# Pad stores on two queues, a wide product moved into the expert table, and eight more constant products at the start

### What is the reference?

```python
def ffn(hidden, router_w, expert_gate, expert_up, expert_down, shared_gate, shared_up, shared_down):
    x = hidden.reshape(-1, d)
    logits = jnp.einsum('td,ed->te', x, router_w)
    top_idx = jnp.argmax(logits, axis=-1)
    score = jax.nn.sigmoid(jnp.max(logits, axis=-1))
    onehot = jax.nn.one_hot(top_idx, n_experts, dtype=x.dtype)
    xs = x * score[:, None]
    g = jnp.einsum('td,edf->etf', xs, expert_gate)
    u = jnp.einsum('td,edf->etf', xs, expert_up)
    eo = jnp.einsum('etf,efd->etd', silu(g) * u, expert_down)
    moe_out = jnp.einsum('te,etd->td', onehot, eo)
    sh = silu(x @ shared_gate) * (x @ shared_up) @ shared_down
    return (moe_out + sh).reshape(seq, bs, d)

x = x + tanh(g_xattn[0]) * attention(ctx, ctx, layernorm(x))   # softmax over 1601 rows
x = x + tanh(g_ffn[0]) * ffn(layernorm(x))
```

### Which lines change?

SyncE keeps the pads of experts 0 to 3; ScalarE loads the counts of experts 4 to 7 and issues their pads on its own queue, between the silus of shared groups 2 and 3. On VectorE the second wide product of group 2 goes between two halves of the table, and both wide products of group 3 go ahead of adding group 1's shared result. On TensorE eight constant products of 128 columns stand ahead of the first turn.

```diff
@@ sync
             sp.wait_ge(S["table_ready"], 1)
-            filled = [sp.alloc_register(f"filled{e}") for e in range(E)]
-            sp.load(filled, count_i[0:1, 0:E])
-            for e in range(E):
+            filled = [sp.alloc_register(f"filled{e}") for e in range(E // 2)]
+            sp.load(filled, count_i[0:1, 0:E // 2])
+            for e in range(E // 2):
                 n = sp.snap(filled[e], min_val=0, max_val=NT * 128)
                 sp.dma_start(sorted_x[bass.ds(n + e * REGION * 128, 128), :], empty[:, e, :]).then_inc(S["pads_stored"], 16)
             sp.wait_ge(S["table_ready"], 3)
@@ scalar
             wide_silu(2, 0)
             exp_top(B - 1, 1)
             wide_silu(2, 1)
+            act.wait_ge(S["table_ready"], 1)
+            filled = [act.alloc_register(f"filled{e}") for e in range(E // 2, E)]
+            act.load(filled, count_i[0:1, E // 2:E])
+            for e in range(E // 2, E):
+                n = act.snap(filled[e - E // 2], min_val=0, max_val=NT * 128)
+                act.dma_start(sorted_x[bass.ds(n + e * REGION * 128, 128), :], empty[:, e, :]).then_inc(S["pads_stored"], 16)
             for g in range(3, FIRST + 1):
                 wide_silu(g, 0)
                 wide_silu(g, 1)
@@ vector
             sum_tiles()
             wide_hidden(2, 0)
             find_experts()
+            wide_hidden(2, 1)
             sum_before()
             find_tiles()
-            wide_hidden(2, 1)
+            wide_hidden(3, 0)
+            wide_hidden(3, 1)
             add_shared(1)
-            for g in range(3, FIRST + 1):
-                wide_hidden(g, 0)
-                wide_hidden(g, 1)
+            wide_hidden(FIRST, 0)
+            wide_hidden(FIRST, 1)
@@ tensor
             pe.wait_ge(S["matrix_ready"], 3)
+            idle(ps_s, FILL)
             turn_x(0)
             idle(ps_s, FILL)
             pe.wait_ge(S["fold_ready"], 2)
```

### Where does the old version spend its time?

One profiled execution on the slowest core, in us unless ns is written; L12 is line 12 of the kernel. 1 busy time (PEld: TensorE's weight loads), 2 busy tenths in 40 slices (PEclk: granted clock), 3 DMA queues, 4 the chain that ended last, 5 costly groups with the idle time before them and its releaser, 6 DMA issues.

```text
span 346.2 us, 8797 instructions
## 1 busy us (share of the span) xinstructions
PE 332.5 (96%) x2320; PEld 297.1 (86%) x2321; DVE 255.9 (74%) x774; ACT 198.0 (57%) x512; POOL 172.5 (50%) x310
## 2 busy tenths in 40 slices
PE   6989999999999999999999999999989999999993
PEld 6878899998998998989989999988768888888883
DVE  2586877878889878888798787874686666676356
ACT  3354755767759658668586574576223555555320
POOL 6332032375665755756557524336730565656641
PEclk9999999999999999999999999999999999999999
DMA  6990614517347165173371551301422322322176
GB/s 202 305 297 6 193 34 157 184 69 237 101 138 227 45 197 181 54 235 96 139 216 54 172 166 41 113 0 34 136 78 53 85 80 81 89 84 76 47 269 224
DMA packets 45612, 44.98 MB, mean 130 GB/s; under 512 B 3088, under 2 KB 40096, under 8 KB 45584
## 3 DMA queue, kind: packets, MB, share of 16 engines
q1 hardware_dynamic: 43312, 39.97, 37.3%
q0 software_dynamic: 2272, 4.67, 4.1%
HBM read 36.87 MB, written 7.76 MB: 129 GB/s over the span
## 4 chain that ended last, share of the span: by engine, by line
PE 84%; DVE 7%; issue 3%; POOL 2%; ACT 2%; DMA 1%; DVEq 0%; POOLq 0%; ACTq 0%
PE ps_o L1171 25%; PE ps_s L1135 23%; PE ps_s L1422 5%; PE ps_s L1392 3%; PE ps_s L1394 3%; PE ps_s L1393 3%; PE ps_q L1126 2%; PE ps_s L1407 2%; PE ps_s L1239 2%; PE ps_o L1185 2%; PE ps_q L1215 2%; PE ps_q L1148 2%; DVE probs_t_all L790 2%; PE ps_s L1221 1%; PE ps_s L1223 1%
## 5 line engine op out<-in xcount | busy, mean ns | idle before, releaser
L1171 PE MATMUL ps_o<-ctx_rows_all,probs_t_all 128*128 128x129 f32 (+1 forms) x832 | 100.3, 274 | 0.0
L1171 PEld LDWEIGHTS ps_o<-ctx_rows_all,probs_t_all 128*128 128x128 f32 (+1 forms) x832 | 98.1, 191 | 1.6
L1135 PE MATMUL ps_s<-q_t,ctx_raw 128*128 128x256 f32 x384 | 95.4, 380 | 0.4 <-DVE probs_t_all L790 0.4
L1135 PEld LDWEIGHTS ps_s<-q_t,ctx_raw 128*128 128x128 f32 x384 | 68.4, 190 | 7.6 <-issue 0.6
L573 ACT ACTIVATE probs_t_all<-probs_t_all 128x512 f32<-128x512 f32 x96 | 59.2, 623 | 2.9 <-DVE probs_t_all L790 2.9
L790 DVE TENSOR_TENSOR probs_t_all<-ps_s,less_max 128x512 f32<-128x512 f32 x96 | 58.7, 675 | 0.0
L530 POOL DMA_INDIRECT token_y<-y_sorted,numbers x39 | 37.7, 967 | 35.6 <-DVE y_sorted L1071 18.9
L482 POOL DMA_INDIRECT sorted_x<-xs,row_new x32 | 33.1, 1035 | 40.5 <-DVE row_new L859 34.6
L760 DVE TENSOR_TENSOR tops<-ps_s,tops 128x512 f32<-128x512 f32 x64 | 43.8, 685 | 3.9 <-PE ps_s L1135 1.6
L722 ACT ACTIVATE ctx_raw<-ps_s 128x256 f32<-128x256 f32 x39 | 15.0, 384 | 29.0 <-PE ps_s L1394 29.0
L584 ACT ACTIVATE spread_max<-ident,neg_max 128x128 fp32r<-128x128 f32 x32 | 11.1, 394 | 35.0 <-DVE neg_max L780 35.0
(11 more groups left out here) (170 smaller groups left out, 654.0 us busy)
## 6 DMA issues: line engine op xcount, KB each, us to landing
ctx_raw<-ctx_t SPq DMA_DIRECT2D x16, 800.5 KB, 6.0
ctx_rows_all<-ctx_n SPq DMA_DIRECT2D x16, 768.0 KB
x_sorted<-sorted_x SPq DMA_DIRECT2D x39, 64.5 KB
w_raw<-expert_gu SPq DMA_DIRECT2D x8, 256.0 KB, 4.2
probs_t_all<-token_y SPq DMA_DIRECT2D x4, 512.0 KB, 4.9
out<-X SPq DMA_DIRECT2D x7, 256.0 KB, 2.4
X<-x SPq DMA_DIRECT2D x1, 1536.0 KB, 9.1
token_y<-y_sorted,numbers POOLq DMA_INDIRECT x39, 2.2
```

Source lines behind the costliest of these rows:

```text
L1135: last = pe.matmul(ps_s[:, c * T * 128:(c + 1) * T * 128], ctx_raw[par][:, c * 128:(c + 1) * 128], q_t[par][:, :], start=True, stop=True)
L1171: last = pe.matmul(ps_o[:, t * A:(t + 1) * A], probs_t[par][0:n, c, t, :], ctx_rows[par][0:n, c, :], start=(c == 0), stop=(c == KC - 1))
```

### How fast was the old version?

| What | Before |
|---|---|
| median of 3 runs | 347.44 us (347.04 to 347.61) |
| profiled execution, its own time | 348.02 us |
| its span in the profile | 346.2 us |
| TensorE (PE) busy | 332.5 us, 96% |
| VectorE (DVE) busy | 255.9 us, 74% |
| ScalarE (ACT) busy | 198.0 us, 57% |
| GpSimd (POOL) busy | 172.5 us, 50% |
| chain that ended last: TensorE's share | 84% |

### What did the forecast say?

TensorE was taken to bound the kernel, with the change acting where it waits. About 1.2 us gained at the table, with 0.3 lost or 0.9 gained at the start, gave 346.1 us, between 344.9 and 347.4.

### Did it help?

Faster: a run takes 0.73% less time than it did.

The change took the kernel from 347.46 us to 344.65 us (median of four runs each, 344.52 to 345.63 after): the ratio is 0.9927, 95% interval 0.9907 to 0.9947. It is faster by 2.8 us. Timed again with more runs it came to 343.94 us against 346.93 us, ratio 0.9916 (0.9898 to 0.9934).

What follows compares the result with a forecast made beforehand.

Steps and rivals of the forecast that it cites:

- The clock: First batch: closing TensorE's 0.57 us gap lets the clock rise about 3 us earlier, some 0.9 us net; about even odds.
- 0.2 + 0.5 + 0.4 - 0.27: First batch: savings on turn, query and both fills at half cost, less the turn's 0.27 us later start.
- The wide product: Group 3's second, moved to about 253.0: delays the table 0.69 us, removes TensorE's 1.62 us stall, first sorted tile 2 us sooner.
- The pads: Before the tile loads: four per queue end near 253.5, not eight in 4.13 us; first load about 257.6 instead of 258.95.
- way to a slower end: Scatters, not pads, hold the tile loads, pad issues delay silus about 0.7 us, products only cost: 348.4 us; slower 0.08.
- The sum: Whole kernel: -1.2 us around the table, with +0.3 or -0.9 at the start, so -0.9 or -2.1 us.
- 0.3 us lost to the products: First batch: without an earlier clock rise, the eight products end at 7.79 and the turn starts 0.27 us later.
- the smaller of two gains: Into the sorted tiles: of TensorE's some 2 us and the earlier loads, the smaller counts, about 1.2 us.

### Why was the prediction right in direction and short in size?

**The main cause.** Most of the 2.8 us comes from the way into the sorted tiles, and most of the rest from the end of the kernel. Before, TensorE stood 1.62 us behind a wide product that VectorE did only after the whole expert table, and the first expert product started 13.54 us after the counts for that table were ready. The new vector order takes that stall away, and the split pads let the sorted tiles be there when TensorE comes:

| Vector order | Pads | Counts to first expert product, us | TensorE standing on the way, us |
|---|---|---|---|
| old | one queue (the kernel before; with the eight products alone) | 13.54; 13.54 | 1.62; 1.62 |
| old | two queues | 13.43 | 1.52 |
| new | one queue | 12.96 | 0.78 |
| new | two queues (second profile of the change; without the eight products; with twelve increments added to SyncE) | 11.71; 11.79; 12.03 | none |
| new | two queues, first profile of the change | 13.05 | 0.94 |

In the first profile of the change the last scatter landed late and held the tile loads. At the end, the last of the output comes 2.6 us after the first of the last two stores is issued, not 3.4, since SyncE's shorter program has no instruction fetch there. The change without the eight constant products has only these two gains, 1.75 and 0.73 us in its profile, and took 344.74 us, ratio 0.9930, which is 2.4 us. What the products add to that in time, the runs do not show. In the first profile of the change, 1.0 us of the 3.3 between the two spans lies between the first expert product and the last stores, where nothing was changed; the profiled execution of the kernel before, at 348.02 us, was itself 0.6 to 1.0 us above its medians (347.46 and 346.99), and every other profile is 0.5 to 1.0 us shorter there.

**The clock.** The forecast gave even odds to a higher clock once the 0.57 us gap ahead of the first turn was closed, and 0.9 us for it (its terms, 0.2 + 0.5 + 0.4 - 0.27, give 0.83). In all six profiles of kernels with the eight products the turn runs at 2.4 GHz (its records last 0.39 to 0.44 us, against 0.66 at 1.2 GHz without the products), and scores start between 9.72 and 9.87; in both without them they start at 10.59 and 10.71. By the record of the granted clock the high level begins at 6.16 to 7.57 us in the six and at 10.95 and 11.30 in the two (ahead of these moments there is no record; that the level there is 1.2 GHz is read from the products, one every 0.107 us against 0.055 behind them). That the products cause the earlier rise is likely and not shown: in one of the six, the change in its second profile, it came at 6.16, before the first of them at 6.43, and in another, with the old vector order, at 6.66, 0.02 us after the first began. The Trainium skill (TensorE: Matmul & The Clock Gate, "What's actually happening") says that activity releases the throttle. Work in place of the 0.57 us gap fits that; where the rise came ahead of the eight products, TensorE had run the constant products at the start and the weight fold. The Trainium skill (TensorE: Matmul & The Clock Gate, "What you observe") also says that the moment of the rise differs from run to run. The trace agrees: in two executions of the changed kernel it came at 7.34 and 6.16. Only one or two executions of a kernel were profiled, so how often the clock rises early without the products stays open.

What came too easily was that this gain reaches the end. With the products alone the kernel took 346.43 us against 346.99, ratio 0.9994 (0.9977 to 1.001), and without them the change took 344.74 us, against 344.65 and 343.94 with them. In the profiles about 1 us is still there when the expert products start (262.73 against 263.72 with the products alone). What the timed runs lose of it is open; in one execution of the change it was given back where the tile loads waited for a late scatter.

**The wide product.** The forecast said that moving it into the table removes a 1.62 us stall and brings TensorE to the first sorted tile some 2 us sooner. With the split pads it does: without the constant products, so from the same start, the tile was turned at 260.02 instead of 261.80. With the old order put back the stall was there again (1.52 us), the tile was turned at 260.63 though its load had gone out at 256.75, and the kernel took 345.68 us, ratio 0.9965 against 0.9916 to 0.9927 with it. So beside the split pads it is worth 1.3 to 1.7 us.

**The pads.** The forecast put the first tile load at 257.6 once the pads were split, without the effect of the clock, and had the table (ready at 256.4) and 1.1 us for a register load set it. In the change without the eight products it left at 257.72, but that the figure met is luck: the table was ready at 256.09, SyncE had its registers and began to wait about 0.4 us later, and the last scatter, which the forecast had only in its way to a slower end, held it another 1.0 us. Counted from the moment the counts are ready, the load left after 8.5 to 8.8 us in the three executions with eight pads on SyncE, and after 7.4 to 7.7 us in four of five with split pads; in the fifth, the first profile of the change, the scatter landed 5.67 us after its issue and the load left after 8.7 us. So the split usually gives 1 us at the loads, and needs the order to be of use. With the pads alone put back on one queue the kernel took 345.6 us, ratio 0.9974 against 0.9916 to 0.9927, and part of that is the longer end. ScalarE's silus were not delayed, as the way to a slower end had it: the pads' issue ended at 252.09 and the silu ran at 252.40.

**The step that failed.** The sum was 1.2 us gained around the table and, at even odds, 0.9 us gained by the clock or 0.3 us lost to the products, so -0.9 or -2.1 us, with the point between. Two terms were too small. For the table the forecast took the smaller of two gains, TensorE's own 2 us and the loads' (258.95 - 257.6, which is 1.35 and not 1.2). But the loads were not what TensorE waited for before: the first tile was turned 2.85 us after its load was issued, and where TensorE does stand for it, 1.9 to 2.0 us are enough. So about 0.9 us of slack came on top of the loads' gain, TensorE's own gain set the time, and the way became 1.75 us shorter.

The other term is the end, which the sum put at nothing: taking four pads away shortens SyncE's program. All three kernels with eight pads on SyncE show one instruction packet in the last microseconds, 0.6 to 1.0 us after the last store was issued, have that store issued late, and end 3.3 to 3.4 us after the first of the two; the four executions with four pads and no added instructions show no packet and end after 2.6. With the split pads kept and twelve semaphore increments added to SyncE, the fetch came back and the end took 3.2 us; the kernel took 344.73 us where it had taken 343.94, though that profile also lost 0.7 us ahead of its last stores. With the pads put back on one queue the first profile of the change was repeated to within 0.15 us up to the last stores, and the kernel still ended 0.8 us later.

The two, 1.75 and 0.73, account for the 2.4 us without the products. That -2.1 with 0.7 for the end would also give the 2.8 us measured is chance: it has the table too small, and a gain of 0.9 from the clock that the timed runs do not show.

### What carries over to other kernels?

When a stall is taken away, ask what the engine meets next: here the order brought TensorE to the tiles, and the split pads let the tiles be there. On the way to the first expert product the split alone gave 0.1 us and the order alone 0.6, both together 1.5 to 1.8 where the scatter was in time. Before the smaller of two gains is taken, ask whether the other one was a limit at all: a transfer that lands before it is needed has slack to give. A change that adds or removes instructions can shift an instruction fetch, as four pads fewer and twelve increments more did on SyncE; the DMA queues of the last microseconds show a fetch beside the last stores. A microsecond gained early, as by a higher clock at the start, is not gained in the kernel's time until timed runs show it there.

### What did the runs show of the hardware that was not expected?

An instruction fetch by SyncE goes with a late issue of the last store: in the kernel before it was issued 0.38 us after its data were ready, in the changed one after 0.11, and its landing was slower too (the kernel ends 2.3 us after its issue is done before, 1.8 after). The packet itself moves after the late issue, at 344.56 against 343.56, so the trace shows that the two go together, and the run with twelve semaphore increments added to SyncE that the length of its program brings both: its last two stores took 1.09 us to issue, against 0.82 without the increments. What SyncE does in the 0.38 us is not in the records. The Trainium skill (Runtime: NRT & Kernel Launch, "Instruction fetch mechanics") says that crossing a block of instructions is mostly hidden. Beside the last stores it was not: the end took 3.2 to 3.4 us with the packet and 2.6 without it. What the other packets of that queue cost, no run here shows.

The landing of the same scatter, issued at the same moment, differed by over 1 us between executions of the same kernel: the loads behind it left at 256.54 and 257.86.

Some of VectorE's small table operations stretch while GpSimd subtracts. Before, the subtraction ran from 254.36 to 255.11, and this operation of 40 elements took

```profile
254.53 0.65 DVE L971 TENSOR_TENSOR slot_tile<-slot_tile,slot_f 128x40 f32<-128x40 f32 x1
```

After, the subtraction ran from 252.99 to 254.01; the same operation took 0.20 us, and the one that now fell beside GpSimd's scatter and subtraction took 1.00 instead of 0.49. (Before, that one ran beside the scatter alone.) A reduction, with one input, took 0.49 us beside the subtraction as well as without it:

```profile
252.41 1.00 DVE L970 TENSOR_TENSOR past<-past,tiles 128x320 f32<-128x320 f32 x1
...
253.45 0.49 DVE L971 TENSOR_REDUCE slot_base<-past 128x40 f32<-128x320 f32 x1
...
254.21 0.20 DVE L977 TENSOR_TENSOR slot_tile<-slot_tile,slot_f 128x40 f32<-128x40 f32 x1
```

The Trainium skill (GPSIMD Engine Reference, "Specifications") has GpSimd share its SBUF interfaces with VectorE and names VectorE operations with two SBUF inputs as a case of contention. The trace agrees: both of the stretched operations are such, the reduction is not. Here the cost only changed its place.
